# Local attention blocks: the probabilities are normalised on GpSimd before they are transposed, in place of head outputs scaled by inverses spread on TensorE

**Profiler page.** How to read it: one execution, slowest core, us unless ns; L and a number is a source line. 1 busy time by engine, 2 the same in 40 slices (tenths; PEclk the granted TensorE clock), 3 DMA queues, 4 the chain that set the end, 5 groups by cost and what they waited for, 6 DMA issues and landing times. The chain is left out here.

```text
span 611.7 us, 8353 instructions; the slowest of 8 cores (603.0 to 611.7 us)
## 1 busy us (share of the span) xinstructions
PE 528.8 (86%) x2848; PEld 355.1 (58%) x2848; DVE 381.6 (62%) x801; ACT 344.2 (56%) x786; POOL 144.0 (24%) x128
## 2 busy tenths in 40 slices
PE   6899999997779999689989987798869965988897
PEld 2377676775424667336756665576547532555585
DVE  0856584854202558567696864445588989996653
ACT  2487767674536555457758773762864644644232
POOL 0252020200000000122021200324335632673443
PEclk9899999999679999899999998989989986989999
DMA  6920000000034548400000000525345111632452
GB/s 181 315 66 1 1 1 2 1 2 0 2 93 138 155 143 228 138 0 2 1 2 0 3 1 20 119 58 120 72 138 122 52 36 39 138 103 70 107 137 87
DMA packets 31641, 44.25 MB, mean 72 GB/s; under 512 B 2736, under 2 KB 28304, under 8 KB 31344
## 3 DMA queue, kind: packets, MB, share of 16 engines
q1 hardware_dynamic: 31024, 42.78, 25.9%
q10 hardware_dynamic: 576, 0.95, 0.6%
HBM read 37.92 MB, written 5.80 MB: 71 GB/s over the span
## 5 line engine op out<-in xcount | busy, mean ns | idle before, releaser
L611 POOL TENSOR_TENSOR work<-work 128x512 f32<-128x512 f32 x44 | 56.1, 1279 | 115.6 <-DVE work L673 60.5
L595 ACT ACTIVATE work<-psum 128x512 f32<-128x512 f32 (+1 forms) x68 | 39.1, 582 | 70.9 <-PE psum L567 67.0
L567 PE MATMUL psum<-work,w_up 128*128 128x256 f32 x256 | 69.0, 395 | 5.1 <-DVE work L673 4.5
L575 PE MATMUL psum<-work,w_down 128*128 128x256 f32 x256 | 68.8, 393 | 4.4 <-POOL work L611 4.2
L673 DVE SCALAR_TENSOR_TENSOR work<-work,psum 128x512 f32<-128x512 f32 (+1 forms) x68 | 45.1, 666 | 33.9 <-ACT work L595 33.6
L567 PEld LDWEIGHTS psum<-work,w_up 128*128 128x128 f32 x256 | 49.4, 198 | 22.1 <-issue 7.9
L1362 PE MATMUL psum<-wqkv,xn 128*128 128x512 f32 x96 | 54.0, 669 | 7.8 <-DVE work L1405 5.6
L575 PEld LDWEIGHTS psum<-work,w_down 128*128 128x128 f32 x256 | 48.3, 195 | 17.2 <-POOL work L611 8.7
L1553 ACT COPY work<-psum 128x512 f32<-128x512 f32 x64 | 37.8, 591 | 24.9 <-PE psum L1512 12.8
L1572 ACT ACTIVATE work<-psum,work 128x192 f32<-128x192 f32 (+1 forms) x128 | 45.3, 407 | 4.3 <-DVE work L1580 4.2
L1451 POOL TENSOR_TENSOR work<-work 128x512 f32<-128x512 f32 x16 | 20.3, 1270 | 101.1 <-DVE work L1405 101.1
(11 more groups left out here) (212 smaller groups left out, 1083.3 us busy)
## 6 DMA issues: line engine op xcount, KB each, us to landing
work<-expert_weight_rows SPq DMA_DIRECT2D x64, 256.0 KB, 4.3
position_scores<-work SPq DMA_DIRECT2D x8, 640.0 KB, 3.9
work<-position_scores SPq DMA_DIRECT2D x16, 256.0 KB, 4.0
w_up<-in_up_weights SPq DMA_DIRECT2D x1, 2048.0 KB, 12.3
w_down<-in_down_weights SPq DMA_DIRECT2D x1, 2048.0 KB, 17.5
mix<-in_mix_weights SPq DMA_DIRECT2D x2, 789.0 KB, 10.8
qk<-state_readout_rows SPq DMA_DIRECT2D x2, 512.0 KB, 5.1
spare<-state_readout_rows SPq DMA_DIRECT2D x2, 512.0 KB, 4.4
```

Of the source, the lines that this page charges most:

```text
L567: ins = nc.tensor.matmul(up[:, n * SEQ:(n + 1) * SEQ], b.w_up[:, pair * 128:(pair + 1) * 128], self.xn, start=True, stop=True)
L575: ins = nc.tensor.matmul(self.sum, b.w_down[:, q * self.PER_ROUND + n], self.gate_h[q % 3][:, n * SEQ:(n + 1) * SEQ], start=q + n == 0, st ...
L595: nc.scalar.activation(part(self.tanh_h[p % self.TURNS]), part(self.ups[p % self.TURNS]), ACT.Tanh, scale=0.5).then_inc(self.tanh, 1)
L611: return queue.tensor_tensor(h, h, self.weights[load % 2][:, p % self.PER_LOAD], ALU.mult)
```

**Old kernel.**

- median of 3 runs: 621.28 us (613.96 to 627.64)
- profiled execution, its own time: 613.51 us
- its span on the slowest core: 611.7 us (cores 603.0 to 611.7)
- granted TensorE clock of the cores: 0.937 to 0.960
- TensorE (PE) busy: 528.8 us, 86%
- weight load (PEld) busy: 355.1 us, 58%
- VectorE (DVE) busy: 381.6 us, 62%
- ScalarE (ACT) busy: 344.2 us, 56%
- GpSimd (POOL) busy: 144.0 us, 24%

**Computes.**

```python
x = L0_attn_q                                   # (16, 256, 128)
x = x + 0.5 * _L0_ffn_ref(_layernorm(x), ...)   # first local block
x = x + _L0_attn_ref(_layernorm(x), ...)        # attention with relative positions
x = x + 0.5 * _L0_ffn_ref(_layernorm(x), ...)   # second local block
x = x + 0.5 * _L1_ffn_ref(_layernorm(x), ...)   # experts
x = x + _L1_attn_ref(_layernorm(x), ...)        # state space
x = x + 0.5 * _L1_ffn_ref(_layernorm(x), ...)   # experts

def _layer(x, wqkv, qs, ksc, wo, lg, lb, w1, b1, w2, b2):   # _L0_ffn_ref: 2 of these
    h = shift_token(x)
    q, k, v = jnp.split(h @ wqkv, 3, axis=-1)   # 8 heads of 64
    q = l2norm(q) * qs
    k = l2norm(k) * ksc
    q, k = rotary_xpos(q, k)
    o = local_attention(q, k, v)                # windows of 64 keys and the window before
    x = x + o @ wo
    ...                                         # layernorm, w1, gated gelu, w2, residual

def local_attention(q, k, v):
    sim = jnp.einsum('bhwid,bhwjd->bhwij', bq, bk)
    sim = jnp.where(mask, -jnp.finfo(sim.dtype).max, sim)
    attn = jax.nn.softmax(sim, axis=-1)
    out = jnp.einsum('bhwij,bhwjd->bhwid', attn, bv)
```

**Modification.** GpSimd multiplies the probabilities of each group by their inverse sums before TensorE transposes them (`normalise`, an S in the strings of GpSimd). VectorE makes the inverses per group (`inverses`, 6 a pass) and not per tile (2 a pass). The turns of a pass go from 8 to 6, the tile of spread inverses `inv_t` is gone, and bank 3 goes to `o_t` by a plain copy on ScalarE (`copy_heads`) and no longer by a product on VectorE. The exponentials that wait for a turn, so that their tile is free again, now wait for one that follows a normalisation. All eight order strings are new.

```diff
--- before.py
+++ after.py
@@ -1313,7 +1313,7 @@
             sem("query_parts_ready"), sem("key_parts_ready"), sem("query_parts_added"), sem("key_parts_added"), sem("queries_rotated"), sem("keys_rotated"))
         self.zeroed, self.s_ready, self.maxed, self.exped = sem("weights_zeroed"), sem("scores_ready"), sem("scores_maxed"), sem("scores_exped")
         self.p_turned, self.p_copied = sem("probs_turned"), sem("probs_copied")
-        self.o_ready, self.inverted, self.scaled, self.mixed = sem("heads_ready"), sem("sums_inverted"), sem("heads_scaled"), sem("mixed")
+        self.o_ready, self.inverted, self.normalised, self.scaled, self.mixed = sem("heads_ready"), sem("sums_inverted"), sem("probs_normalised"), sem("heads_copied"), sem("mixed")
         self.y_ready, self.mixed_shifted, self.centred, self.h_squared = sem("y_ready"), sem("mixed_shifted"), sem("centred"), sem("hidden_squared")
         self.variance, self.logged, self.inverse, self.normed, self.affine = (
             sem("variance_ready"), sem("log_variance_ready"), sem("rstd_ready"), sem("normed"), sem("affine_done"))
@@ -1327,7 +1327,6 @@
         self.raw, self.cosine, self.sine = two(2 * INNER), two(2 * INNER), two(2 * INNER)
         self.probs_near, self.probs_wide = two(512), two(512)
         self.probs_t = [carve(512) for _ in range(4)]
-        self.inv_t = carve(512)
         self.o_t = carve(4 * SEQ).rearrange("p (j n) -> p j n", j=4)
         self.totalled = sem("exps_totalled")
         self.lens, self.neg_max, self.sums = two(16), two(16), two(16)
@@ -1492,32 +1491,19 @@
     def probs_of(self, m):
         return self.probs_near[m % 2] if m < 2 else self.probs_wide[m % 2]
 
-    TURNS = 8
-    BEFORE = (0, 1, 3, 4, 5, 6)
-
     def turned_upto(self, i, m):
 
-        return self.TURNS * i + self.BEFORE[m] + 1
-
-    def turn(self, pe, i, k):
+        return self.GROUPS * i + m + 1
+
+    def turn(self, pe, i, m):
         nc, b = self.nc, self.b
-        turn = self.TURNS * i + k
-        if k in self.BEFORE:
-            m = self.BEFORE.index(k)
-            pe.wait_ge(self.exped, self.GROUPS * i + m + 1)
-            if turn >= 1:
-                pe.wait_ge(self.p_copied, turn)
-            flat = self.probs_of(m)
-            for n in range(4):
-                ins = nc.tensor.transpose(bank(b, 2)[:, n * 128:(n + 1) * 128], flat[:, n * 128:(n + 1) * 128], b.ident[:])
-        else:
-            t = k // 4
-            pe.wait_ge(self.inverted, 2 * i + t + 1)
+        turn = self.GROUPS * i + m
+        pe.wait_ge(self.normalised, turn + 1)
+        if turn >= 1:
             pe.wait_ge(self.p_copied, turn)
-            for head in range(LH):
-                j, side = divmod(head, 2)
-                inverse = self.sums[i % 2][:, 8 * t + head:8 * t + head + 1].broadcast_to([128, LD])
-                ins = nc.tensor.matmul(bank(b, 2)[64 * side:64 * side + 64, j * 128:(j + 1) * 128], inverse, b.ident[:], start=True, stop=True)
+        flat = self.probs_of(m)
+        for n in range(4):
+            ins = nc.tensor.transpose(bank(b, 2)[:, n * 128:(n + 1) * 128], flat[:, n * 128:(n + 1) * 128], b.ident[:])
         ins.then_inc(self.p_turned, 1)
 
     def values(self, pe, i, u):
@@ -1536,21 +1522,18 @@
                                            start=c == 0, stop=c == t)
         ins.then_inc(self.o_ready, 1)
 
-    def copy_turned(self, act, i, k):
-        turn = self.TURNS * i + k
+    def copy_turned(self, act, i, m):
+        turn, pair = self.GROUPS * i + m, 3 * i + m // 2
         act.wait_ge(self.p_turned, turn + 1)
-        if k in self.BEFORE:
-            m = self.BEFORE.index(k)
-            pair = 3 * i + m // 2
-            if pair >= 2:
-                act.wait_ge(self.o_ready, pair - 1)
-            dst = self.probs_t[2 * (pair % 2) + m % 2]
-        else:
-            tile = 2 * i + k // 4
-            if tile >= 1:
-                act.wait_ge(self.scaled, tile)
-            dst = self.inv_t
-        self.nc.scalar.copy(dst, bank(self.b, 2)).then_inc(self.p_copied, 1)
+        if pair >= 2:
+            act.wait_ge(self.o_ready, pair - 1)
+        self.nc.scalar.copy(self.probs_t[2 * (pair % 2) + m % 2], bank(self.b, 2)).then_inc(self.p_copied, 1)
+
+    def copy_heads(self, act, i, t):
+        act.wait_ge(self.o_ready, 3 * i + (1, 3)[t])
+        if t == 0 and i >= 1:
+            act.wait_ge(self.mixed, i)
+        self.nc.scalar.copy(self.o_t[:, :, t * 128:(t + 1) * 128], bank(self.b, 3).rearrange("p (j n) -> p j n", j=4)).then_inc(self.scaled, 1)
 
     def exps(self, act, i, m):
         t, heads, n = self.group(m)
@@ -1595,22 +1578,24 @@
         self.nc.vector.tensor_reduce(self.sums[i % 2][:, first:first + 2 * len(heads) - 1:2],
                                      self.probs_of(m).rearrange("p (h k) -> p h k", h=len(heads)), AX, ALU.add).then_inc(self.totalled, 1)
 
-    def finish_heads(self, dve, i, k):
-        v, t = self.nc.vector, k // 2
-        tile = 2 * i + t
-        sums = self.sums[i % 2][:, 8 * t:8 * t + 8]
-        if k % 2 == 0:
-            if i % 2 in self.TOTALLED:
-                dve.wait_ge(self.totalled, self.totals_of(i, (2, 6)[t]))
-            dve.wait_ge(self.exped, self.GROUPS * i + (2, 6)[t])
-            v.reciprocal(sums, sums).then_inc(self.inverted, 1)
-        else:
-            dve.wait_ge(self.p_copied, self.TURNS * i + (3, 8)[t])
-            dve.wait_ge(self.o_ready, 3 * i + (1, 3)[t])
-            if t == 0 and i >= 1:
-                dve.wait_ge(self.mixed, i)
-            chunks = lambda ap: ap.rearrange("p (j n) -> p j n", j=4)
-            v.tensor_tensor(self.o_t[:, :, t * 128:(t + 1) * 128], chunks(bank(self.b, 3)), chunks(self.inv_t), ALU.mult).then_inc(self.scaled, 1)
+    def sums_of(self, i, m):
+        t, heads, _ = self.group(m)
+        first = 8 * t + heads[0]
+        return self.sums[i % 2][:, first:first + 2 * len(heads) - 1:2]
+
+    def inverses(self, dve, i, m):
+        if i % 2 in self.TOTALLED:
+            dve.wait_ge(self.totalled, self.totals_of(i, m + 1))
+        dve.wait_ge(self.exped, self.GROUPS * i + m + 1)
+        sums = self.sums_of(i, m)
+        self.nc.vector.reciprocal(sums, sums).then_inc(self.inverted, 1)
+
+    def normalise(self, pool, i, m):
+        t, heads, n = self.group(m)
+        pool.wait_ge(self.inverted, self.GROUPS * i + m + 1)
+        probs = self.probs_of(m).rearrange("p (h k) -> p h k", h=len(heads))
+        probs = probs[:, :, -n:] if t else probs
+        pool.tensor_tensor(probs, probs, self.sums_of(i, m).unsqueeze(2).broadcast_to([128, len(heads), n]), ALU.mult).then_inc(self.normalised, 1)
 
     def mix_tensor(self, pe, i, k):
         nc, b = self.nc, self.b
@@ -1707,12 +1692,12 @@
             else:
                 v.scalar_tensor_tensor(out=b.x[:, cols], in0=y, scalar=0.5, in1=b.x[:, cols], op0=ALU.mult, op1=ALU.add).then_inc(self.x_ready, 1)
 
-    def chains(self, projects, scores, turns, values, mixes, norms=(), totals=(), heads=(), lengths=()):
+    def chains(self, projects, scores, turns, values, mixes, norms=(), totals=(), heads=(None, ()), lengths=(), inverses=()):
 
         passes = range(self.PASSES)
         steps = lambda step, ks: ((step, i, k) for i in passes for k in ks)
         return {"P": steps(*projects), "S": steps(*scores), "T": steps(*turns), "V": steps(*values), "M": steps(*mixes),
-                "N": steps(self.inverse_norms, norms), "U": ((self.totals, i, m) for i in passes if i % 2 in self.TOTALLED for m in totals), "H": steps(self.finish_heads, heads), "R": steps(self.lengths, lengths)}
+                "N": steps(self.inverse_norms, norms), "U": ((self.totals, i, m) for i in passes if i % 2 in self.TOTALLED for m in totals), "H": steps(*heads), "I": steps(self.inverses, inverses), "R": steps(self.lengths, lengths)}
 
     @staticmethod
     def in_order(order, queue, chains, guest):
@@ -1725,15 +1710,15 @@
                 step(queue, i, k)
 
     def tensor(self, pe):
-        chains = self.chains((self.project_tensor, range(10)), (self.pair_scores, (0, 2, 4)), (self.turn, range(self.TURNS)), (self.values, range(3)),
+        chains = self.chains((self.project_tensor, range(10)), (self.pair_scores, (0, 2, 4)), (self.turn, range(self.GROUPS)), (self.values, range(3)),
                              (self.mix_tensor, range(2, 9)))
         self.in_order(self.orders["tensor"], pe, chains, self.beside.tensor)
 
     def scalar(self, act):
         none, groups = (None, ()), range(self.GROUPS)
         self.nc.scalar.preload_act_table_set("natural_log_exp_and_others")
-        chains = self.chains((self.project_scalar, range(10)), (self.exps, groups), (self.copy_turned, range(self.TURNS)), none, (self.mix_scalar, (3, 4, 5, 6, 7)),
-                             norms=range(2))
+        chains = self.chains((self.project_scalar, range(10)), (self.exps, groups), (self.copy_turned, groups), none, (self.mix_scalar, (3, 4, 5, 6, 7)),
```

(29 more changed lines are left out.)

**After the run.**

| | before | after |
|---|---|---|
| median of the runs | 618.79 us (4 runs) | 607.38 us (4 runs) |
| profiled execution | 613.51 us | 605.39 us |
| span of its slowest core | 611.7 us | 603.6 us |
| first local block, median of 8 cores | 143.7 us | 143.1 us |
| attention stage between the blocks | 84.9 us | 84.2 us |

The account below looks back on a forecast made before the run. TensorE was taken as the fullest engine in the two local blocks; six tenths of its removed 17.4 us, about 10 us, off a base between 613.5 and 621.3 us gave 609 us, range 599 to 621 us.

Parts of the forecast that it names:

- The main cause: In the two local blocks, TensorE loses 128 products that spread the inverse sums: 17.4 us, about 1.1 us per tile.
- The share of TensorE's work that counts: In the local blocks, six tenths of TensorE's removed 17.4 us was to count, so about 10 us comes off.
- a base: Starting time for the whole kernel: the run profiled before took 613.5 us, the median was 621.3 us; 609 us expected.
- Where it counts: TensorE's 17.4 us count where it is full (15.00 of 15 us, 24.18 of 25 us), not at the blocks' ends.
- The chain of small steps: At the blocks' ends, level: 0.2 + 1.0 us of inverse and product added, 1.1 + 0.6 us of spread and eviction leave.
- The costs of GpSimd: In the local blocks, 48 added products, 16 at about 1.3 us and 32 at 1.0 us, some 52 us.
- VectorE's inverses: In the local blocks, 32 more reciprocals on VectorE at 197 ns, 6.3 us.
- The strongest way to the other side: GpSimd's in-order queue delays normalisations, TensorE stalls 1.5 us in each of 16 tiles: about 635 us; slower had chance 0.09.

**Why the prediction was right in size, and the cost it left out.**

The prediction was 609 us with 599 to 621 us; 607.38 us were measured, 1.2% under the kernel before.

**The main cause held.** The kernel got faster because TensorE no longer makes the 128 products that spread the inverse sums. With these products put back into the new kernel, and used by nobody, it took 620.0 us and not 607.4 us: 12.6 us, more than the whole gain, and 0.84% slower than the old kernel. The two local blocks, 143.1 and 142.0 us, went to 150.3 and 147.7 us. With seven of eight of these products left out of the old kernel, in its old order, the time fell by 1.4%, and the blocks by 3.8 and 2.6 us, as TensorE's busy time in them fell by 5.6 and 4.4 us. In both orders and both blocks a microsecond of TensorE's work is worth some 0.6 to 0.9 us.

**The share of TensorE's work that counts** was put at six tenths of 17.4 us, some 10 us, with nothing set against it. Taken by itself the removal was worth more: 12.9 us, three quarters, in the two blocks. What was missing is a cost of the new steps and their order, which the prediction took to come out level. It can be read from the new kernel with the products put back, which has the old kernel's work on TensorE: its first block is 6.6 us longer than the old kernel's (150.3 for 143.7 us) and its second 0.5 us shorter (147.7 for 148.2 us). So 12.9 us came off and 6.1 us went on: 6.8 us net in the blocks, four tenths of the 17.4 us.

**That the total came so near was partly luck.** It stood on a base between the 613.5 us of the run profiled before and a median of three of 621.3 us; 609 us is 10 us under 619 us. The old kernel measured 614.0 to 614.8 us as the median of later runs beside the kernels told of here. A base some 5 us too high and a saving of 10 us for a measured 7.5 us partly cancelled; from 614 us the same sum would have given 604 us.

**Where it counts** was put where TensorE is full, by stretches with 15.00 of 15 us busy in the first block and 24.18 of 25 us in the second, and not at the ends of the blocks. That is right as far as the removal goes, 7.2 us in the first block and 5.7 us in the second. But the change as a whole gave the first block 0.6 us (143.7 to 143.1 us) and the second 6.2 us (148.2 to 142.0 us). In the first, the 6.6 us of new steps and order ate the 7.2 us of the removal: TensorE was busy for 6.5 us less and idle for 5.8 us more, of which 5.2 us of idle time stand there with the products put back too (medians of eight cores: idle 12.9 us before, 18.1 us with the products put back, 18.7 us after). In the second, idle was 21.3, 21.8 and 24.9 us: there the new steps and order cost next to nothing, and the idle time came as the products went. About 1 us of the second block's gain came with a clock of 0.98 for 0.97. A full engine says that its work is dear; it doesn't say that a change that removes work and adds dependent steps will keep the difference.

The Trainium skill, Perfetto Trace Analysis, section Identifying the Most-Contended Engine, judges TensorE's headroom by its use of peak and the share of weight loads, and not by the busy time of products. Here weight loads (first block 94.80 of 143.90 us, second 85.15 of 149.60 us) and products (130.79 and 127.97 us) give the same rank, and what the removal alone was worth agrees with it (7.2 and 5.7 us). The change as a whole does not, as the block named first gained 0.6 us: a share tells what TensorE's work is worth, not what new steps and a new order cost.

**The chain of small steps** was expected to come out level, inverse and product against spread and eviction. As direct waits of TensorE in the first block it did: 1.9 us for GpSimd's product and 0.8 us for the copy of the heads after; 1.6 us for the eviction and the inverses ahead of the spread products and 0.9 us for VectorE's product of the heads before. The length of the added product was hidden: with it cut to one column of each head, its median time from 827 to 193 ns, the new kernel took 608.0 us. What was not level is the new steps together with the order that has to make room for them, 6.6 us in the first block. Read in the trace after, around 131 us: inverse, product, transpose.

```profile
130.78 0.17 DVE L1591 RECIPROCAL work<-work 128x4 f32<-128x4 f32 x1
...
131.03 1.04 POOL L1598 TENSOR_TENSOR work<-work 128x512 f32<-128x512 f32 x1 [6.16 <-DVE work L1591]
...
132.12 0.66 PE L1506 MATMUL psum<-ident,work 128*128 128x128 f32 x4 [1.22 <-POOL work L1598]
```

The inverse starts at 130.78 us, the transpose at 132.12 us: 1.34 us, of which TensorE was idle for 1.22 us. That is the step that the order has to cover, 48 times.

**The costs of GpSimd** were put at 1.3 us and 1.0 us a product, 52 us in all. They were 1.04 and 0.84 us, 43.5 us; the rows of 1270 ns that they were taken from are sums of two whole tiles, and here one operand is a single number per row and head. GpSimd was also said to do little in these blocks, by three stretches; over the whole blocks it had been busy for 25.7 and 26.4 us. VectorE's inverses took 4.7 us more than before and not 6.3 us. None of it changed the result.

**The strongest way to the other side** was a fixed order that stalls TensorE at every tile, at about 635 us. It is real, and the new strings are what avoids it: with the new steps put into the old strings the kernel took 633.1 us, of which one misplaced step of the other work on GpSimd (sums for the attention stage) was 6.3 us in the first block; with that moved it took 626.2 us, 2.1% slower than before, with blocks of 147.6 and 157.8 us, the second at a clock of 0.92, with TensorE idle for 32.0 us of it. With GpSimd's product cut to one column in the first of these two, the second block went from 157.8 to 151.1 us, 6.7 of its 9.6 us of excess, though with a clock up from 0.92 to 0.93 or 0.94. So GpSimd's place between exponential and transpose costs much of what was feared where the order doesn't cover it, and its length costs nothing where it does.

**What stays open** is whether an order exists that covers the new steps in the first block for less than 6.6 us. The waits that grew there are those for the layer norm's steps and the gated layer (2.3 to 3.6 us, 1.6 to 3.2 us, and a new one of 1.8 us) and for VectorE's rotations (2.6 to 3.6 us). The first three are as long with the products put back, so they did not grow because TensorE arrives sooner with less to do; only the wait for the rotations was back at 2.6 us on some cores. The new one of 1.8 us comes with the order: with the old steps in the new strings it was 1.9 us, with the new steps in the old strings 0.2 us. The one of 3.2 us is not told apart: 3.2 us and 2.6 us in these two runs, for 1.6 us before. The old steps in the new strings took 637.6 us (blocks of 157.0 and 158.6 us), but there the spread turns had to be placed by hand, and TensorE waited 5.3 us for evictions of the one bank of the transposes; so the price of the strings alone, in microseconds of the block, is not shown. Nor is it shown how much of the 7.2 and 5.7 us came of where the products were put back, ahead of two of the six transposes of a pass.

**What to carry to other kernels.**

Where engines run fixed in-order lists, write a stage's length as the bottleneck's busy time and its idle time, and forecast both: work taken off it counts at most of its price (here 0.6 to 0.9 us a microsecond), but new dependent steps and the order that covers them have a price of their own (here 6.6 us in one block and nothing in the other). A run that puts the removed work back, used by nobody, tells the two apart. The same steps took 607.4 us in an order made for them and 626.2 us in the old one, so a change of steps must not be judged in the old order, nor an order by itself. Take the base of a forecast from runs that agree, not from a median of three that spread over 2%.

**What the runs showed of the hardware.**

The granted clock of TensorE was lowest in the block with the most idle time: 0.92 in the second block with 32.0 us idle (the new steps in the old order, the misplaced step moved), 0.97 with 21.3 us before, 0.98 with 24.9 us after. These are means over the block between the two levels of 1.2 and 2.4 GHz. But idle time alone doesn't set them: one core of that same run had 0.96 with 32.4 us idle, and the old steps in the new strings had 0.95 to 0.97 with 31.6 us (median). What the clock costs can be read between cores of one run: 157.8 us at 0.92 and 153.8 us at 0.96.

A product or sum on GpSimd and a sum of two SBUF tiles on VectorE slow each other when they overlap. In the trace after:

```profile
118.88 1.04 POOL L1454 TENSOR_TENSOR work<-work 128x512 f32<-128x512 f32 x1
...
119.48 1.00 DVE L1440 TENSOR_TENSOR work<-work 128x512 f32<-128x512 f32 x1
...
119.89 1.73 POOL L1450 TENSOR_TENSOR work<-work 128x512 f32<-128x512 f32 x1
```

The medians of the last two over the span are 692 ns and 1272 ns. VectorE's sum began 0.44 us before the end of a product on GpSimd and took 1.00 us; GpSimd's sum began 0.59 us before the end of VectorE's and took 1.73 us. In both the later one grew by the overlap less some 0.14 us, while the product that had begun first kept its 1.04 us. The other rows of this core, and of the slowest core before, fit: of the sixteen such sums on VectorE, four before and five after were longer than 0.69 us, and these alone overlapped GpSimd's work by more than 0.06 us. The worst took 1539 ns in the kernel after, and 1091 ns before, and the mean went from 763 to 838 ns over 16 of them. The Trainium skill, GPSIMD Engine Reference, section Specifications, says that GpSimd shares its SBUF interfaces with VectorE and contends with VectorE instructions of two SBUF inputs; this trace agrees. On the same page, section Engine selection, GpSimd is put at about half of VectorE's speed for operations of two inputs: 1272 for 692 ns here, 1.8 times.

GpSimd's product with an operand that is one number per row and head took 1042 ns for 512 columns, where its sum of two whole tiles took 1265 ns at best; the two differ in operation as well as in operand, and no run tells which it is. And one product of 128 columns alone took TensorE 0.41 us, while eight in a row, written by turns to the two halves of the output's partitions, took 1.09 us: leaving out seven of eight took away 62% of their time.
